# Self-attention on one core: values projected inside the weighing, a reordered seam, and turns in two parts

### Which function is being tuned?

```
qkv = x @ W_qkv                       # (4, 1024, 256) @ (256, 3072)
q, k, v = split(qkv); 16 heads of 64
score = q k^T / 8, lower triangle only
wmat = softmax(score)
out = (wmat v) @ W_out
x = layernorm(x + out)
...                                   # cross-attention, then 8 experts
```

### What was edited?

The values of pair n+1 are projected inside the weighing of pair n-1, into the upper halves of the four banks, and copied out after the weighing between the two output copies. All four query and key projections of the next pair follow tile 7's scores. Scores and exponentials get other places, part of the exponentials in the buffer of `wo`, which is then loaded at the end of the attention. VectorE turns tiles 4 to 6 in a near and a far part. On the sync queue the spreading of the values goes ahead of the store.

```diff
-PROB_AT = (0, 128, 384, 896, 0, 896, 0, 896)
+PROB_AT = ((0, 1024), (0, 1152), (0, 1408), (1, 0), (0, 384), (0, 1024), (1, 0), (0, 0))
+SCORES_AT = (0, 128, 512, 0, 0, 0, 0, 0)
...
+                    if not (last and n8 == PAIRS - 1):
+                        spread_values(n + 1, (n8 + 1) % 2)
                     if not (first and n8 == 0):
                         store(n - 1, (n8 + 1) % 2)
-                    if not (last and n8 == PAIRS - 1):
-                        spread_values(n + 1, (n8 + 1) % 2)
...
+            sp.wait_ge(x_ready, 16 * NI - 2)
+            sp.dma_start(g_in["wo"][:, :, :], d["wo"]).then_inc(g_loaded, 16)
             store(NI - 1, 1)
...
+                            mm = pe.matmul(O[:, t // 2, 256 + t % 2 * P:256 + t % 2 * P + P],
+                                           xf[:, kt, t * P:(t + 1) * P],
+                                           wraw[:, par, kt, 2, :], start=(fresh and kt == 0),
+                                           stop=(kt == KT - 1), skip_group_check=not fresh)
...
-                wait(pe, p_ready, 16 * n + (0 if t < 2 else 2 * t - 2 if t < 4 else 2 * t))
+                wait(pe, p_ready, 16 * n + (0 if t < 3 else 4 if t == 3 else 2 * t))
...
             def iteration(n, par, first, last):
                 before = (lambda *tiles: None) if first else (lambda *tiles: weigh(n - 1, 1 - par, tiles))
-                if first:
-                    pe.wait_ge(split0, 4)
-                project(n, par, K1)
+                scores(n, par, 2)
                 if not first:
                     spread(n - 1, 1 - par)
-                project(n, par, Q1)
-                scores(n, par, 2)
                 scores(n, par, 3)
...
                 before(0)
                 scores(n, par, 4)
                 before(1, 2)
                 scores(n, par, 5)
-                before(3, 4, 5)
+                before(3)
+                if not last:
+                    project_values(n + 1, 1 - par, V0, first)
+                before(4, 5)
                 scores(n, par, 6)
-                before(6, 7)
+                before(6)
                 if not last:
...
+                    project_values(n + 1, 1 - par, V1, first)
+                before(7)
                 scores(n, par, 7)
                 if not last:
...
+                    for u in (Q0, K0, K1, Q1):
+                        if u in (Q0, K1):
+
+                            pe.wait_ge(v_ready, 2 * n + 3 + u // K1)
+                            if not first:
+                                pe.wait_ge(put_ready, 2 * n - 1 + u // K1)
+                        pe.wait_ge(split, 2 * n + (1 if u == Q0 else 2))
+                        project(n + 1, 1 - par, u)
                     scores(n + 1, 1 - par, 0)
                     scores(n + 1, 1 - par, 1)
...
-                for t in (2, 3, 4, 5):
+                for t in (2, 3, 4, 5, 6):
                     expo(n, t)
-                if not first:
-                    put(n - 1)
-                expo(n, 6)
+                for c in range(2):
+                    if not first:
+                        put(n - 1, (c,))
+                    if not last:
+                        values(n + 1, (V0, V1)[c])
                 if not last:
                     keep(n + 1, 1 - par, Q0)
+                expo(n, 7, (0,))
+                if not last:
                     keep(n + 1, 1 - par, K0)
-                expo(n, 7)
+                expo(n, 7, (1,))
                 if not last:
-                    values(n + 1, V0)
-                    values(n + 1, V1)
+                    keep(n + 1, 1 - par, K1)
+                    keep(n + 1, 1 - par, Q1)
...
+            def turn_far(n, par, t, h):
+                if t == 4:
                     wait(dve, o_ready, n)
                 at = t if par == 0 else 11 - t
-                x = prob[:, h, PROB_AT[t]:PROB_AT[t] + (t + 1) * P].rearrange("p (k b j) -> p k b j", b=4, j=32)
-                ins = dve.transpose(near[h][:, at, 0:min(t + 1, 4)], x[:, 0:min(t + 1, 4)])
-                if t >= 4:
-                    ins = dve.transpose(far[h][:, at - 4, 0:t - 3], x[:, 4:])
-                ins.then_inc(x_ready, 1)
+                dve.transpose(far[h][:, at - 4, 0:t - 3], blocks(t, h)[:, 4:]).then_inc(x_ready, 1)
```

More of the change, by code:

```diff
@@ L60, in self_attention @@
         qs = sb("qs", [P, L])
-        ks = sb("ks", [P, 3, 512])
+        ks = sb("ks", [P, L])
         v = sb("v", [P, LT, P])
         vrep = sb("vrep", [P, 2, 4, LT, P])
-        prob = sb("prob", [P, 2, 1920])
+        late = g_in["wo"][:, :, :].rearrange("p a n -> p (a n)").rearrange("p (h n) -> p h n", h=2)
+        prob = [sb("prob", [P, 2, 1792]), late]
         both = [x2r[:, :, :].rearrange("p t n -> p (t n)")[:, 0:8192], sb("turned", [P, 8192])]
@@ L87, in self_attention @@
         O = ctx.enter_context(nc.psum_tensor("O", [P, 4, 512], F32))
-        Q0, K0, V0, V1, K1, Q1 = range(6)
-        BANK = {V0: 2, Q0: 1, K0: 0, V1: 3, K1: 0, Q1: 1}
+        V0, V1, Q0, K0, K1, Q1 = range(6)
+        BANK = {Q0: 0, K0: 1, K1: 2, Q1: 3}
         zero = sb("zero", [P, ROW])
@@ L114, in self_attention @@
         rb_ready = sem("rb_ready")
+        near_done = sem("near_done")
         o_ready = sem("o_ready")
@@ L121, in done @@
         def done(k, u):
-            return (V0, V1, Q0, K0).index(u) + 1 if isinstance(k, int) and k == 0 and u < K1 else 6 * k + u + 1
+            return 6 * k + u + 1
         wv = w_qkv.rearrange("(kt p) (three c) -> p kt three c", p=P, three=3)
@@ L165, in _ @@
                          zero[:, :].unsqueeze(1).to_broadcast([P, XT, ROW])).then_inc(zero_out, 16)
-            names = ("wk", "wvx:wv", "ctxT", "wo", "wq", "wox", "wg", "bq", "bk", "bv", "bo", "bg")
+            names = ("wk", "wvx:wv", "ctxT", "wq", "wox", "wg", "bq", "bk", "bv", "bo", "bg")
             for name in names:
@@ L198, in _ @@
             load_ot(sp, OT, g_in["ot"], in_ready, 0, 0)
+            sp.wait_ge(x_ready, 16 * NI - 2)
+            sp.dma_start(g_in["wo"][:, :, :], d["wo"]).then_inc(g_loaded, 16)
             store(NI - 1, 1)
             load_x_in(sp, d, g_in["xin"], in_ready, 0, 0)
-            sp.wait_ge(g_loaded, 16 * len(names))
+            sp.wait_ge(g_loaded, 16 * len(names) + 16)
             sp.wait_ge(in_ready, 32)
@@ L304, in _, with project @@
             pe.wait_ge(const_ready, 8)
-            def project(k, par, u):
-                bank = O[:, BANK[u]]
+            def project(k, par, u, fresh=True):
                 if u in (V0, V1):
                     for a in range(4):
-                        t = 4 * (u // V1) + a
+                        t = 4 * u + a
                         for kt in range(KT):
-                            mm = pe.matmul(bank[:, a * P:(a + 1) * P], xf[:, kt, t * P:(t + 1) * P],
-                                           wraw[:, par, kt, 2, :], start=(kt == 0), stop=(kt == KT - 1))
-                else:
-                    qk, c = int(u in (K0, K1)), u // K1
+                            mm = pe.matmul(O[:, t // 2, 256 + t % 2 * P:256 + t % 2 * P + P],
+                                           xf[:, kt, t * P:(t + 1) * P],
+                                           wraw[:, par, kt, 2, :], start=(fresh and kt == 0),
+                                           stop=(kt == KT - 1), skip_group_check=not fresh)
+                else:
+                    bank = O[:, BANK[u]]
+                    qk, c = int(u in (K0, K1)), int(u in (K1, Q1))
                     terms = [(w, x, kt) for kt in range(KT) for w, x in ((wl, xh), (wh, xl), (wh, xh))]
@@ L327, in scores @@
                     pe.wait_ge(qk_ready, 4 * n + 4)
-                wait(pe, p_ready, 16 * n + (0 if t < 2 else 2 * t - 2 if t < 4 else 2 * t))
-                width, base = (t + 1) * P, (t % 2) * 512 if t < 4 else 0
+                wait(pe, p_ready, 16 * n + (0 if t < 3 else 4 if t == 3 else 2 * t))
+                width, base = (t + 1) * P, SCORES_AT[t]
                 for c in range((width + 511) // 512):
@@ L332, in scores @@
                     at = slice(base + 512 * c, base + 512 * c + n_cols)
-                    keys = slice(0, n_cols)
-                    part = par if c == 0 else 2
+                    keys = slice(512 * c, 512 * c + n_cols)
                     for h in range(2):
                         rows = slice(h * D, h * D + D)
-                        pe.matmul(S[h][:, at], qs[rows, t * P:(t + 1) * P], ks[rows, part, keys],
+                        pe.matmul(S[h][:, at], qs[rows, t * P:(t + 1) * P], ks[rows, keys],
                                   start=True, stop=True)
@@ L352, in spread @@
                 else:
-                    pe.wait_ge(v_ready, 2 * n + 4)
+                    pe.wait_ge(qk_ready, 4 * n + 6)
                 for at in range(LT):
                     t = at if par == 0 else LT - 1 - at
-                    mm = pe.transpose(O[:, 2 + at // 4, (at % 4) * P:(at % 4 + 1) * P],
```

(132 more changed lines are left out.)

### Where does the old version spend its time?

How to read it: one execution, slowest core, us unless ns; L and a number is a source line. 1 busy time by engine, 2 the same in 40 slices (tenths; PEclk the granted TensorE clock), 3 DMA queues, 4 the chain that set the end, 5 groups by cost and what they waited for, 6 DMA issues and landing times. The chain is left out here.

```text
span 1917.4 us, 58909 instructions
## 1 busy us (share of the span) xinstructions
PE 1697.4 (89%) x24330; PEld 1246.1 (65%) x24331; DVE 1156.5 (60%) x2279; ACT 771.6 (40%) x1679; POOL 498.4 (26%) x652
## 2 busy tenths in 40 slices
PE   6999999999999999999999499998998508999996
PEld 4777666776667666776677367776776305776774
DVE  4767666766667666767676256666666403455553
ACT  3555454555545454555555113333333201222221
POOL 1111131211131111312120124443443261333332
PEclk8999999999999999999999699999999759999999
DMA  8434344342434333443434211111110366001110
GB/s 245 111 85 112 80 109 106 92 103 77 110 97 116 77 99 94 117 99 90 104 82 96 79 55 56 56 56 56 56 56 1 131 232 215 30 29 33 33 33 13
DMA packets 110256, 168.70 MB, mean 88 GB/s; under 512 B 15016, under 2 KB 75767, under 8 KB 109784
## 3 DMA queue, kind: packets, MB, share of 16 engines
q1 hardware_dynamic: 104472, 146.37, 28.2%
q0 software_dynamic: 5280, 13.80, 2.2%
q10 hardware_dynamic: 288, 5.24, 0.6%
HBM read 67.68 MB, written 31.49 MB: 52 GB/s over the span
## 5 line engine op out<-in xcount | busy, mean ns | idle before, releaser
L523 DVE TENSOR_REDUCE nmax<-S 128x1 f32<-128x640 f32 (+7 forms) x512 | 361.5, 749 | 334.9 <-PE S L342 334.5
L464 ACT ACTIVATE prob<-S,nmax 128x640 f32<-128x640 f32 (+7 forms) x512 | 375.2, 738 | 301.5 <-DVE nmax L523 288.5
L337 PE MATMUL S<-ks,qs 64*128 64x512 f32 (+3 forms) x1536 | 319.7, 525 | 29.7 <-ACT prob L464 27.2
L374 PE MATMUL O<-x2r,vrep 32*64 32x96 f32 (+3 forms) x8192 | 319.6, 293 | 17.1 <-issue 16.2
L374 PE MATMUL O<-turned,vrep 32*64 32x256 f32 (+3 forms) x8192 | 320.7, 294 | 9.3 <-issue 9.3
L374 PEld LDWEIGHTS O<-x2r,vrep 32*64 32x64 f32 x8192 | 268.1, 131 | 42.5 <-issue 20.9
L374 PEld LDWEIGHTS O<-turned,vrep 32*64 32x64 f32 x8192 | 268.0, 131 | 11.6 <-issue 11.2
L337 PEld LDWEIGHTS S<-ks,qs 64*128 64x128 f32 x1536 | 134.1, 189 | 146.4 <-issue 110.7
L264 POOL TENSOR_TENSOR ob<-ob,xin 128x1024 f32<-128x1024 f32 x32 | 77.7, 2428 | 575.5 <-ACT ob L478 575.5
L318 PE MATMUL O<-ot,wh 128*128 128x512 f32 x512 | 162.7, 399 | 0.8 <-issue 0.8
L538 DVE STREAM_TRANSPOSE x2r<-prob 128x512 f32<-128x512 f32 (+3 forms) x256 | 150.9, 589 | 2.8 <-PE O L374 2.6
(11 more groups left out here) (158 smaller groups left out, 2291.1 us busy)
## 6 DMA issues: line engine op xcount, KB each, us to landing
vrep<-v SPq DMA_DIRECT2D x512, 128.0 KB, 2.4
ot<-attention_t SPq DMA_DIRECT2D x8, 2048.0 KB, 8.3
w<-in_ffn_W SPq DMA_DIRECT2D x16, 1024.0 KB, 9.5
wraw<-in_attn_W_qkv SPq DMA_DIRECT2D x64, 192.0 KB, 3.6
attention_t<-ob SPq DMA_DIRECT2D x16, 512.0 KB, 2.7
attention_t<-ob SPq DMA_DIRECT2D x128, 64.0 KB, 1.7
sorted_rows<-zero SPq DMA_DIRECT2D x1, 5148.0 KB, 19.0
x2r<-sorted_rows POOLq DMA_DIRECT2D x39, 132.0 KB, 2.4
```

Source lines behind the costliest of these rows:

```text
L337: pe.matmul(S[h][:, at], qs[rows, t * P:(t + 1) * P], ks[rows, part, keys], start=True, stop=True)
L374: mm = pe.matmul(O[h * D:(h + 1) * D, a, cols], vrep[rows, par, q, k, h * D:(h + 1) * D], x[h][rows, at, k % 4, q, :], start=(k == 0 and q ...
L464: act.activation(prob[:, h, PROB_AT[t]:PROB_AT[t] + (t + 1) * P], S[h][:, base:base + (t + 1) * P], ACT.Exp, bias=nmax[:, t, h:h + 1], acc ...
L523: dve.tensor_reduce(nmax[:, t, h:h + 1], S[h][:, base:base + (t + 1) * P], AX.X, ALU.max, negate=True).then_inc(max_ready, 1)
```

### What were the times without the change?

| what | us |
|---|---|
| one pair, from tile 7's maxima (739.49) to the next pair's (771.48) | 32.0 |
| TensorE busy in 739.50 to 771.50 | 30.56 |
| granted clock there | 1.00 |
| the two value copies of ScalarE (742.99) | 1.07 |
| the two output copies of ScalarE (765.73) | 1.09 |
| scores of tiles 0 and 1 on TensorE (743.23 to 744.44) | 1.21 |
| scores of tile 2 with mask (748.22 to 749.25) | 1.03 |

### What did the forecast say?

TensorE's order and waits bound the self-attention; the sync queue's late store decides. Waits of 7.5 or 9.9 us, 8.7 on average, less hidden waits give 8.2 in 30 pairs, 246 us: 2160 us, range 2085 to 2225.

### Did it help?

The edit cost 13.7% of the run time.

The changed kernel takes 2184.06 us (median of 4 runs, 2180.72 to 2186.76) against 1917.18 us for the kernel before on the same chip: a ratio of 1.1372, 95% interval 1.1341 to 1.1403. It is 266.9 us slower.

A forecast was written before the change was run, and what follows sets the result against it.

The forecast's parts named there:

- two copies of the output and two of the values: After a weighing ends, two copies out and two value copies come before the sixteen issues: about 2.2 us.
- sixteen issues: On the sync queue, issuing the sixteen spreading transfers ahead of the store takes 11.3 us per pair.
- GpSimd's copy: After the store lands, GpSimd refills the output buffer with reciprocals: 1.04 us, with signals 1.3.
- TensorE's own work: Tile 7's scores 2.0, four projections 5.9 and three small tiles' scores 2.1, before TensorE needs the reciprocals: 10.0 us.
- landing of an even pair's store: On the sync queue after the sixteen issues, an even pair's store takes 2.7 us.
- issuing and landing of an odd pair's store: On the sync queue, an odd pair's eight issues take 3.94 us, the last landing 1.7 after its issue: about 5.1.
- wait of TensorE, even and odd store: TensorE can go on at 17.5 or 19.9 us, its work lasts 10.0, so it stands still 7.5 or 9.9.
- mean wait: TensorE's standing still before turning the reciprocals, averaged over even and odd pairs: 8.7 us.
- two terms at nothing: The prediction named no clock loss behind waits, and counted nothing for the moved value projection and the exponentials' new places.
- The waits of the scores for exponentials: Tile 4's scores waiting for tile 3's exponentials may grow by about the 0.69 us removed elsewhere; counted as nothing.
- 15 off for other waits that the long one hides: About half a microsecond per pair of TensorE's other waits hidden by the long one, lowering 8.7 us to 8.2.
- The forecast's rival: The store lands before the reciprocals need it; only the removed wait counts, 30 times 0.69, about 1895 us; faster had 0.06.

### Why was the prediction right?

**The main cause.** The change puts the sixteen transfers that spread the values ahead of the store of the previous pair's output, on a queue that issues in order. The output buffer can take the next reciprocals only when that store has landed, and TensorE, which is the limiting engine, turns those reciprocals early in the next iteration. TensorE therefore stood still behind a store 30 times, 256.8 us in all, where the kernel before has no such wait. With only the store put ahead again the changed kernel took 1902.41 us instead of 2184.06; with only this swap made in the kernel before, that one took 2392.71 us instead of 1921.01. Each of the two runs alone would leave a rival; together they show that the order is needed and that it suffices.

**The forecast of 2160 us, range 2085 to 2225, held; 2184.06 was measured.** It added up, from the end of a weighing, two copies of the output and two of the values, the sixteen issues, the store's landing and GpSimd's copy, took off TensorE's own work until it needs the reciprocals, and multiplied the rest by 30. This is the mechanism that the runs show, and these terms came out nearly right:

| term, per pair | forecast | measured |
|---|---|---|
| sixteen issues | 11.3 us | 10.4 us on average |
| landing of an even pair's store | 2.7 us | 3.4 us |
| issuing and landing of an odd pair's store | 5.1 us | 5.4 us at 791 |
| TensorE's own work | 10.0 us | 9.7 us at 779 |
| wait of TensorE, even and odd store | 7.5 and 9.9 us | 7.40 and 9.31 us at 748 and 788 |
| mean wait | 8.7 us | 256.8 / 30 = 8.6 us |

The row that the forecast shows for the sixteen issues has 12.24 us; its 11.3 stands in no row shown, and the average in the kernel before is 11.2.

**What the transfers cost the store is their time on the queue.** Each landed 2.4 us after its issue, but sixteen of them held the queue for 10.11 us in the pairs read, 0.63 us each. With eight of them ahead of the store instead of sixteen the wait was 3.5 us a pair. That the queue was held by the issuing and not by the bytes is likely, but not shown: the DMA engines were busy meanwhile (a share of 0.90 from 786 to 791 us). For the issuing speaks that the first of the sixteen, which found them nearly idle, took 0.58 us to issue and the last 0.59, and that all of that pair landed 2.3 to 2.5 us after their issue. The Trainium skill, in "DMA: Bandwidth & Descriptors", section "Issuing engines are not separate DMA queues", calls the time to initiate a transfer "usually small relative to the DMA itself"; that fits one transfer here, 0.6 us beside 2.4, but not a series, where the sixteen issues add up to 10.11 us.

**That the number came so close is in part luck.** The prediction put two terms at nothing, and what they are worth nearly cancels. The first is what a wait leaves behind. The granted clock behind a wait was 0.50, that is 1.2 GHz, where it had been 1.00 before the wait; the transposes took 1.97 us instead of 1.04 and tile 3's scores 2.08 instead of 1.08, so 1.93 us were lost. With only the order swapped in the kernel before, the time rose by 471.7 us and the waits by 30 times 14.0, which leaves 52 us, 1.7 a pair. Keeping TensorE at work through the wait, with products that are thrown away, held the clock at 1.00 and took 37.8 us off, though GpSimd refilled the buffer 0.7 us later in a pair. An estimate from these is 50 to 60 us for the clock. The Trainium skill describes the two levels in "TensorE: Matmul & The Clock Gate", section "What's actually happening": throttled is the default, and activity releases it. The trace agrees with the two levels, 0.50 and 1.00.

The second term is the rest of the change, which the prediction also counted as nothing, and which is a gain. With the store first the changed kernel is 18.6 us faster than the kernel before (ratio 0.9908, 0.9885 to 0.9932), with 27.2 us of waiting for the reciprocals still in it where the kernel before has 5.9; without these 21.3 us it would be 40 us faster, an estimate. Most of that shows in three other waits of TensorE, here in the kernel before:

```profile
PE O L374 <- issue: 24.0, 24, 2.6
PE O L318 <- ACT ob L478: 20.1, 29, 0.8
PE S L337 <- ACT prob L464: 16.3, 30, 3.7
```

The wait that the value projection was moved to fill, 20.1 us for the copies out of the banks before the query projection, is gone. The waits of the weighing, 24.0 us, whose cause the profile does not show, are 5.0 with the store first. The waits of the scores for exponentials grew from 16.3 to 22.2, as the prediction thought they might. How the gain divides between the moved projection, the new places of the exponentials and the split turns was not tried. So from 1917.2 us the wait adds 259 (with 1.9 more at the end of the attention) and the clock 50 to 60, and the rest takes off 40 or somewhat more; the forecast had 261, nothing, and 15 off for other waits that the long one hides.

The forecast's rival, a store that lands in time and 1895 us, is nearly what the kernel took with the store first, 1902.41 us; it failed in the changed kernel because there the store did not land in time.

### What carries over to other kernels?

An order of issues on a queue is a dependency: a transfer waits for the issuing of everything ahead of it, so ask who waits for the last one, and put first what frees a buffer on the critical path and not what becomes ready first. Here the spread values are needed one whole iteration later, and the store within the next few microseconds. When a wait of several microseconds is added to the limiting engine, look at the clock behind it too.

### What was not expected of the hardware?

The clock can fall after a wait, and not only in it: with 26 products in the first part of the wait, TensorE stood still for 3.01 us, ran 0.9 us of transposes at 1.00 and then fell to 0.50 for the next 2.0 us, while it was busy. Nor does the length of the standing still decide alone: with eight of the sixteen transfers ahead of the store, the transposes behind a wait of 2.65 us ran at 0.50 and took 1.97 us. And of two stores that move the same 512 KB, the single transfer landed 3.4 us after its issue (2.7 in the kernel before), while the queue needed 4.05 us only to issue the eight parts of the other.
